# Two-layer recurrent block on one core: four PSUM banks for the gate's last products, and other places for six query blocks

### Which function is being tuned?

```python
def L0_attn(xn):                       # 32 query heads, 8 key heads, 128 wide
    q, k = rope(xn @ Wq.T), rope(xn @ Wk.T); v = xn @ Wv.T
    scores = q @ k.T / sqrt(128)
    scores = where(|i - j| < 128, -inf, scores)     # the near band is masked
    return softmax(scores) @ v @ Wo.T
def L0_ffn(xn):                        # the gate
    scores -> top 8 of 128 slots -> softmax w
    aux_out = (w @ aux_values) @ Wvd.T @ Wvu.T
    u = clip(0.5 * norm_var + 2.5 * sigmoid(gelu(xn @ Wu1.T + bu1) @ Wu2.T + bu2), 0, 5)
    gate = sigmoid(w1 * clip((u - 0.5) / 1.5, 0, 1) + bias); gate = 0 where gate < 0.05
    return xn + gate * aux_out
xn = LN(x); x = x + L0_attn(xn) * silu(L0_ffn(xn))
```

### What does the change do?

In the preamble, lump 3 is issued on TensorE after the 16 small products of the gate's learned part, and no longer ahead of them. The 8 `aux` products use banks 2 to 5 in turn instead of 4 and 5, so each waits for the update four tiles back and no longer for the one two tiles back; they are issued in one row, and lumps 4 and 5 follow them. On ScalarE `q_hi(3)` stands after the third tanh and no longer after the second; `raw_copy(4)` and `q_hi(4)` stand behind all eight; `raw_copy(5)` comes last, and `q_hi(5)` moves behind the second exponential (end of step 1). In the first head group the lumps for the second halves of the queries move from steps 1, 3, 6, 9 to 2, 5, 8, 11, and the five lumps of the next group from 11, 14, 17, 20, 23 to 13, 16, 18, 20, 23. The other groups keep their places. Where the notes `early` and `oproj_at` depend on the steps of the lumps, they follow.

```diff
--- before.py
+++ after.py
@@ -262,11 +262,13 @@
             for g in range(KV0):
                 t = g * TG
                 if g == 0:
-                    out += [(1, "q", 0, 0, 1), (3, "q", 0, 1, 1), (6, "q", 0, 2, 1), (9, "q", 0, 3, 1)]
+                    out += [(2 + 3 * j, "q", 0, j, 1) for j in range(GQ)]
+                    out += [(13, "k", 1, 0, 0), (16, "q", 1, 0, 0), (18, "q", 1, 1, 0), (20, "q", 1, 2, 0), (23, "q", 1, 3, 0)]
                 else:
                     out += [(t + 2, "q", g, 1, 1), (t + 5, "q", g, 2, 1), (t + 8, "q", g, 3, 1)]
+                if 0 < g < KV0 - 1:
+                    out += [(t + 11, "k", g + 1, 0, 0)] + [(t + 14 + 3 * j, "q", g + 1, j, 0) for j in range(GQ)]
                 if g + 1 < KV0:
-                    out += [(t + 11, "k", g + 1, 0, 0)] + [(t + 14 + 3 * j, "q", g + 1, j, 0) for j in range(GQ)]
                     out += [(t + 27, "k", g + 1, 0, 1), (t + 31, "q", g + 1, 0, 1)]
             return out
 
@@ -834,23 +836,21 @@
                     last = pe.matmul(psum[:, 2 + t // 4, (t % 4) * P:(t % 4 + 1) * P], sc[:, t, :], ident[:],
                                      start=True, stop=True, is_transpose=True)
                 last.then_inc(s["eT_psum"], 1)
-                lump(3)
                 pe.wait_ge(s["gelu_out"], b + 1)
                 for t in range(NT):
                     last = pe.matmul(psum[:, O, t:t + 1], zt[:, t * P:(t + 1) * P], wu2_c[:], start=True, stop=True)
                 last.then_inc(s["learned_psum"], 1)
+                lump(3)
                 pe.wait_ge(s["eT_done"], b + 1)
 
                 def aux(t):
-                    if t >= 2:
-                        pe.wait_ge(s["g0_lin"], ONE + NT * b + t - 1)
-                    pe.matmul(bank(4 + t % 2), eT[:, t, :], auxvu[:], start=True, stop=True).then_inc(s["aux_psum"], 1)
-
-                for t in range(NT // 2):
+                    if t >= 4:
+                        pe.wait_ge(s["g0_lin"], ONE + NT * b + t - 3)
+                    pe.matmul(bank(2 + t % 4), eT[:, t, :], auxvu[:], start=True, stop=True).then_inc(s["aux_psum"], 1)
+
+                for t in range(NT):
                     aux(t)
                 lump(4)
-                for t in range(NT // 2, NT):
-                    aux(t)
                 lump(5)
 
 
@@ -1212,15 +1212,11 @@
                 for t in range(NT):
                     act.wait_ge(s["g0_lin"], ONE + NT * b + t + 1)
                     act.activation(ex_a[:, t, :], xn[:, t, :], ACT.Tanh, scale=0.5).then_inc(s["g0_exp"], 1)
-                    if t == 1:
+                    if t == 2:
                         q_hi(3)
-                        raw_copy(4)
-                    if t == NT - 1:
-                        q_hi(4)
-                        raw_copy(5)
-                q_hi(5)
-
-
+                raw_copy(4)
+                q_hi(4)
+                raw_copy(5)
                 def exp(t):
                     act.wait_ge(s["negmax_ready"], N0 + t + 1)
                     need(act, "t_full", 2 * (N0 + t - 2))
@@ -1268,6 +1264,8 @@
                         t_hi(t - 2)
                     if t < NS and not early:
                         exp(t)
+                    if t == 1:
+                        q_hi(PRE_LUMPS - 1)
                     if t % TG == TG - 1 and g + 1 < KV0:
                         k_hi(g + 1, 1)
                     if t - Q_HI in LUMP_AT and LUMPS[LUMP_AT[t - Q_HI]][1] == "q":
@@ -1484,7 +1482,7 @@
 
                 for t in range(NT):
                     dve.wait_ge(s["aux_psum"], NT * b + t + 1)
-                    dve.scalar_tensor_tensor(xn[:, t, :], psum[:, 4 + t % 2, :], coef[:, t:t + 1], xn[:, t, :],
+                    dve.scalar_tensor_tensor(xn[:, t, :], psum[:, 2 + t % 4, :], coef[:, t:t + 1], xn[:, t, :],
                                              ALU.mult, ALU.add).then_inc(s["g0_lin"], 1)
                     if t >= 2:
                         g0_out(t - 2)
```

### What did one profiled run look like?

The page is one execution under the profiler, slowest core; times in us unless marked ns, Lnnn a source line. Parts: engine busy times, 40 slices in busy tenths (PEclk is TensorE's granted clock), DMA queues, the critical chain, the costliest instruction groups (busy, mean ns, idle before and its releaser), DMA issues.

```text
span 3666.9 us, 57663 instructions
## 1 busy us (share of the span) xinstructions
PE 3422.9 (93%) x21536; PEld 2736.2 (75%) x21536; DVE 2548.2 (69%) x4837; ACT 1867.4 (51%) x3842; POOL 1321.1 (36%) x1431
## 2 busy tenths in 40 slices
PE   5899999999999997999879999999999999979998
PEld 3688888888888886744347888888888888866443
DVE  4677767766776777688456777677677767767883
ACT  2455545555555553177624555555555545522774
POOL 2533333434433321334135343434333333223331
PEclk8999999999999998899979999999999999987999
DMA  4211110101111010000022110101111110100001
GB/s 155 69 30 35 30 35 24 44 22 43 30 30 38 24 64 32 12 14 17 22 90 71 27 41 24 44 18 41 35 30 35 30 35 24 58 32 12 16 16 43
DMA packets 75958, 137.03 MB, mean 37 GB/s; under 512 B 14274, under 2 KB 14788, under 8 KB 75172
## 3 DMA queue, kind: packets, MB, share of 16 engines
q1 hardware_dynamic: 73316, 128.11, 12.4%
q10 hardware_dynamic: 2368, 5.24, 0.4%
HBM read 76.29 MB, written 9.83 MB: 23 GB/s over the span
## 4 chain that ended last, share of the span: by engine, by line
PE 82%; DVE 5%; ACT 5%; issue 4%; POOL 2%; DMA 1%; POOLq 0%; SPq 0%; DVEq 0%; ACTq 0%
PE psum L233 20%; PE psum L235 19%; PE psum L234 19%; PE psum L884 10%; PE psum L1036 4%; ACT p L1310 3%; PE psum L1014 3%; PE psum L995 2%; PE psum L873 1%; PE psum L1049 1%; PE psum L1005 1%; DVE nm L1649 1%; DVE junk L1646 1%; DVE probs L1505 1%; DMA pr_x<-in_x 0%
## 5 line engine op out<-in xcount | busy, mean ns | idle before, releaser
L1514 DVE TENSOR_TENSOR pT_lo<-psum,pT_hi 128x512 fp32r<-128x512 f32 (+1 forms) x1024 | 590.4, 618 | 476.8 <-ACT pT_hi L1236 476.8
L1227 ACT ACTIVATE probs<-psum,stat 128x896 f32<-128x896 f32 x512 | 518.7, 1013 | 324.9 <-DVE stat L1497 323.0
L1236 ACT ACTIVATE pT_hi<-psum 128x512 fp32r<-128x512 f32 (+1 forms) x1024 | 500.9, 544 | 319.0 <-PE psum L884 309.3
L1497 DVE TENSOR_REDUCE stat<-psum 128x1 f32<-128x896 f32 x512 | 553.2, 1081 | 4.4 <-PE psum L235 4.2
L1505 DVE TENSOR_SCALAR probs<-probs,stat 128x896 f32<-128x896 f32 x512 | 492.0, 961 | 18.2
L233 PE MATMUL psum<-pT_hi,v_lo 128*128 128x256 f32 x1792 | 500.5, 279 | 4.1 <-issue 3.8
L235 PE MATMUL psum<-pT_hi,v_hi 128*128 128x256 f32 x1792 | 499.8, 279 | 0.0
L234 PE MATMUL psum<-pT_lo,v_hi 128*128 128x256 f32 x1792 | 498.6, 278 | 0.0
L604 POOL TENSOR_TENSOR qT_lo<-q_f,qT_hi 128x512 fp32r<-128x512 f32 x128 | 166.3, 1299 | 870.7 <-ACT qT_hi L1158 870.7
L884 PE MATMUL psum<-ident,probs 128*128 128x128 f32 x3584 | 475.1, 273 | 0.2
L233 PE MATMUL psum<-kT_hi,qT_lo 128*128 128x512 f32 (+1 forms) x1024 | 458.7, 448 | 5.3 <-ACT probs L1227 5.3
(11 more groups left out here) (229 smaller groups left out, 7035.6 us busy)
## 6 DMA issues: line engine op xcount, KB each, us to landing
swp<-raw SPq DMA_DIRECT2D x320, 128.0 KB, 2.4
w_st<-in_wq SPq DMA_DIRECT2D x64, 256.0 KB, 2.6
w_st<-in_wo SPq DMA_DIRECT2D x64, 256.0 KB, 2.6
pr_x<-in_x SPq DMA_DIRECT2D x1, 4096.0 KB, 14.0
xn<-in_x ACTq DMA_DIRECT2D x2, 2048.0 KB, 9.1
w_st<-in_wk SPq DMA_DIRECT2D x16, 256.0 KB, 2.6
w_st<-in_wv SPq DMA_DIRECT2D x16, 256.0 KB, 2.6
g_scratch<-xn SPq DMA_DIRECT2D x2, 2048.0 KB, 8.2
```

The costliest lines, as they stand in the source:

```text
L1227: act.activation(probs[:, t % 3, :], psum[:, 2 * (t % 2):2 * (t % 2) + 2, :] .rearrange("p a n -> p (a n)")[:, 0:KEYS], ACT.Exp, bias=stat ...
L1236: act.activation(pT_hi[:, (t // 2) % 2, 4 * k:4 * k + n, (t % 2) * P:(t % 2 + 1) * P], psum[:, TA + k, 0:n * P].rearrange("p (k n) -> p k ...
L1497: dve.tensor_reduce(stat[:, 0, t % 4:t % 4 + 1], psum[:, 2 * (t % 2):2 * (t % 2) + 2, :] .rearrange("p a n -> p (a n)")[:, 0:KEYS], AX.X, ...
L1514: dve.tensor_tensor(pT_lo[dst], psum[:, TA + k, 0:n * P].rearrange("p (k n) -> p k n", k=n), pT_hi[dst].bitcast(F), ALU.subtract).then_inc ...
```

### How fast was the old version?

| what | value |
|---|---|
| time, median of 3 runs | 3670.72 us (3667.02 to 3672.57) |
| profiled execution: its own time, span | 3668.66 us, 3666.9 us |
| mean granted TensorE clock | 0.963 of full speed |
| PE busy | 3422.9 us (93%) |
| DVE busy | 2548.2 us (69%) |
| ACT busy | 1867.4 us (51%) |
| POOL busy | 1321.1 us (36%) |
| chain that ended last, by engine | PE 82%, DVE 5%, ACT 5%, issue 4%, POOL 2%, DMA 1% |

### What was predicted before the run?

TensorE was taken to bound the kernel, with only idle time between about 97 and 180 us of each sequence winnable. Gains of 1.6 and about 0.4 us made 2 us per sequence, 4 in all: 3666.5 us, range 3656 to 3676.

### What happened to the run time?

About level: a run takes 0.24% more time than it did.

The changed kernel takes 3679.62 us (median of 13 runs; 3675.94 to 3681.3 us) against 3670.72 us before (13 runs as well): ratio 1.0024, 95% interval 1.0016 to 1.0033. It is slower by 8.9 us, and 3679.62 lies above the range of the prediction.

A forecast was written before the change was run, and what follows sets the result against it.

The forecast's parts named there:

- the place of lump 3: Gate, ScalarE: lump 3 ends near 99.3 us, its copy ahead of the tanh, which comes 1.6 us later for the chain.
- TensorE hardly to idle past 200 us: Both sequences: only TensorE's idle time between about 97 and 180 us of each can be won.
- The way to slower that was named: Tanh costs 1.6 us, lump 5's rotation delays fourth scores, output weights hold the rest: about 3675 us; slower given 0.10.
- The gain: Each sequence: 1.6 us gained to the value products plus about 0.4 us at the output product, 2 us per sequence.
- The part up to the first exponential: Chain, then lumps 4 and 5: updates end near 113.7 us, first exponential near 121.9 instead of 124.25, 2.3 us earlier.
- the order of TensorE: After first exponential: 2.7 us wait stays, 2.4 us copy wait goes, a 2.8 us gap-filling lump comes later; 1.6 us gained.
- the wait for the output weights: Ahead of first output product: 3.1 us wait ends when last weights are split; TensorE may wait longer, only about 0.4 us added.

### Why was the prediction wrong?

The prediction was 3666.5 us, 4 us faster; measured was 3679.62, 8.9 us slower.

- **The main cause: the place of lump 3, a term that was mis-sized.** The prediction had seen that the copy of lump 3 would hold up the gate's tanh on ScalarE, and put it at 1.6 us per sequence. It is 4.7 us at the tanh and about 7.2 us from step 40 on, in each sequence. With lump 3 alone put back ahead of the small products the kernel took 3664.8 us, 14.8 us less than the changed one and 5 less than before. The mechanism was right and the size was wrong: lump 3 was taken to end at 99.3 us, with the durations of the old order. In the changed kernel it ends at 104.2 (102.3 on the clock of the profile before). The 16 small products take 3.57 us there and not 1.84, and lump 3 5.3 us and not 4.1, with TensorE at its lower level; the stretch from 92 to 105 us was granted 0.54 of full speed and not 0.89. These 1.7 and 1.2 us are nearly the whole of what the forecast missed at the tanh (4.65 less 1.6).
- **A term that was left out: VectorE's short operations beside GpSimd's rotation.** Between the tanh and the first update of `xn` the changed kernel takes 6.29 us and the one before 4.84. Two short operations on VectorE were stretched by the rotation of lump 3 before; with the tanh right behind the copy that starts the rotation it is three. That adds 1.45 us, so the first update is 6.1 us late on its own account.
- **How much of it is the order on ScalarE.** With the copy of lump 3 moved behind the two small tanhs, and nothing else, the kernel took 3670.8 us, 8.8 less than the changed one. TensorE's clock was as low in that run (granted 0.55), and the first update of `xn` still came within 0.2 us of its place with lump 3 first: the late product reaches the head of the chain through ScalarE's order. But the run removes the meeting with GpSimd as well, and what the changed order would cost at the full clock was not measured.
- **The step that was not seen: a block of queries at step 20.** The prediction took TensorE hardly to idle past 200 us and so had no term at all for the new places at steps 16, 18 and 20. At step 20 ScalarE's copy waits 5.17 us for a rotation that stands on GpSimd behind two jobs of step 19, TensorE stops for 2.48 us, and the sequence loses 4.2 us for good. With that block alone at step 21 the kernel took 3670.95 us, 8.7 less. It could have been read ahead from the lists: ScalarE does `q_hi` and the weight copy at the very end of step 19, GpSimd's rotation of the lump of step 18 follows both, and the copy at step 20 comes right after.
- **The way to slower that was named** (the tanh 1.6 us later, lump 5's rotation holding ScalarE for 3 us behind the second exponential, output weights; 3675 us) does not explain the loss. The rotation of lump 5 did hold ScalarE, for 3.97 us, but it does so for 4.03 us in the kernel with both losses cured, at 3656.7 us; what it costs by itself was not measured.
- **The gain was real, and larger than was put.** The prediction had 2 us per sequence, with 1.6 us for the later tanh already taken off, so 3.6 us without it. With lump 3 ahead of the small products and the step-20 block at step 21, what is left of the change (four banks, later copies, one lump less among the first steps) took 3656.7 us against 3670.7: 14 us faster, 7 per sequence. The part up to the first exponential was forecast well: 2.3 us and the 1.6 taken off are 3.9, and in that kernel it starts 4.3 us earlier in sequence 1 and 3.7 in sequence 2, its offset at the start taken off. What was too low is the part behind it. The prediction let the order of TensorE and the wait for the output weights take back some of the lead; in fact the lead grew, to 5.8 and 7.0 us at step 24, and the wait ahead of the first output product moved along with everything else (3.1 us long before, 2.3 after).
- **So the sum**: 14 us won, 14 to 15 lost to lump 3's place, 8 to 9 to the step-20 block; 9 us slower. Each half of the change looked nearly harmless alone, because each holds a gain and a loss: the new steps without the new preamble took 3671.8 us, the new preamble without the new steps 3672.4 us. Neither loss is clear of the noise, and the two do not add up to the 9 us of the whole; the gains of the halves seem to overlap in part, which was not taken apart.

### What carries over to other kernels?

When work is moved on one engine, look at what stands behind its consumer in the next engine's own list: a copy that waits holds up every small operation behind it, and if one of those heads a serial chain, the chain pays in full. Do not carry over the duration of moved work from its old place: here 16 small products and the lump behind them, after a wait of 1.1 us, took 8.8 us with TensorE at its lower clock; with the durations of the old order it is 5.9. And when a periodic job is packed closer, check for each new place whether its resource was released in the step before, by engines that do so as their last job.

### What did the runs show of the hardware?

A VectorE operation on 128 x 8 numbers takes 0.17 us with GpSimd idle, as at 101.13 and 101.38 us in the run that had lump 3's copy behind the two small tanhs. In the changed kernel the same two lines took 1.28 and 1.26 us, at 107.78 and 109.14 us, and a third 1.24 us at 104.92. GpSimd's rows of that stretch:

```profile
104.86 1.27 POOL L596 TENSOR_TENSOR q_f<-raw,cosT 128x512 f32<-128x512 f32 x1 [7.61 <-ACT raw L1152]
107.78 1.26 POOL L598 TENSOR_TENSOR swp<-swp,sinT 128x512 f32<-128x512 f32 x1 [1.65 <-DMA swp<-raw]
109.12 1.26 POOL L600 TENSOR_TENSOR q_f<-q_f,swp 128x512 f32<-128x512 f32 x1
```

Each of the three slow VectorE operations begins with a GpSimd operation and ends within 0.03 us of its end (106.16 against 106.13, 109.06 against 109.04, 110.40 against 110.38 us): the short operation was held for the whole of the long one. In the kernel before, one that began at 100.23 us, in the middle of a GpSimd operation (99.81 to 101.07 us), took 0.88 us and ended at 101.11. The operations of that size that fell between GpSimd's, at 106.23 to 106.97 us, took 0.17 us each. The Trainium skill, page "GPSIMD Engine Reference", section "Specifications", says that GpSimd's interfaces to SBUF are shared with VectorE, with contention for VectorE instructions in a 2-port mode or with two SBUF inputs; the trace agrees that there is contention, and shows its size here: such an operation takes about seven times as long.

TensorE's two levels show, in the changed kernel, in the steps between starts of 512-column products: 0.43 us inside lump 3 (99.42, 99.84, 100.27 us) and 0.23 us inside lump 2 (84.26, 84.49, 84.71 us). The Trainium skill, page "TensorE: Matmul & The Clock Gate", section "Wait — 56ns, not 53.3ns?", gives 426.7 ns at 1.2 GHz and 215.7 ns at 2.4 GHz for 512 columns; the trace agrees with the first and has slightly more for the second.
